# Router, experts and prologue of a fused test-time-training layer, laid out anew: expert tiles taken from the recurrence's tiles, router columns beside the learning rates, own banks for two groups' rows, zero products in TensorE's waits

## The chip, the cores and the metric

The kernel runs on one core of a Trainium2 chip. The metric is the device time of one execution in microseconds, as the median of several runs; lower is better. Engines are named as the profile does: PE is TensorE, DVE is VectorE, ACT is ScalarE, POOL is GpSimd, SP the queue that issues most transfers.

## The reference

A float32 input x of 4 sequences (B) of 256 tokens with 256 channels is normalised, and feeds two branches. The attention branch is a recurrence over minibatches of 16 tokens with 32 heads of 8 channels; the other is a router with eight experts of which each token takes two. The output is x + attention * silu(experts).

```python
xn = _layernorm(x)
# attention: q, k, v projections; learning rates eta; then for each of 16 minibatches, per head:
Z1 = xk @ W1_s + b1_s
grad = _ln_fused_l2_bwd(Z1, xv - xk, ln_w, ln_b)
Attn1 = jnp.tril(xq @ xk.swapaxes(-1, -2))
b1_bar = b1_s - jnp.tril(eta_mb) @ grad
Z1_bar = xq @ W1_s - eta_mb * Attn1 @ grad + b1_bar
W1_new = W1_s - (last_eta * xk).swapaxes(-1, -2) @ grad
b1_new = b1_s - jnp.sum(last_eta * grad, axis=-2, keepdims=True)
out = xq + _ln(Z1_bar, ln_w, ln_b)
# after the scan: s = _ln(out, post_norm) @ o_w.T
# experts: logits = xn @ router_gate.T; the two best of 8, weights by softmax over the two
h = up * silu(gate);  y = sum over the two experts of weight * (h @ expert_down[e])
return x + s * silu(y)
```

## The kernel before

The order of every engine's work is written out by hand, and semaphores join the engines. The 256 tokens of a sequence are cut into eight groups (NG) of 32; a group takes the same 32 tokens of all four sequences, so it has 128 rows, one tile of `x_bt` and of `xn`. Two minibatches of 16 tokens make a group.

The recurrence runs on DVE, `minibatch(j, ring, m)`. Its steps are serial: the product L755 and the sum L766 (scores of the keys), small steps to the variance `sxx`, a square root that ACT makes (`step_std`, one table load and two short instructions), the reciprocal L790, more small steps, the product L816 and the sum L821, and the new weights L824. Between them stand `fill(0)`, `fill(1)` and `fill(2)`, places in which DVE does other work: in `fill(0)` of a group's first minibatch it transposes the rows of the next group (L695, L691, L699) out of a PSUM bank.

PE makes the rows of the next group (`tile(j, 0)`: keys, L990, and targets, L996), four score tiles per group (`tile(j, 1)` to `tile(j, 4)`, L1020), the start of a group's outputs with the saved weights (`group_start`, L1082) and their end (`group_end`, L1096), and the experts. All rows and all score tiles go through bank 2, and each waits until ACT or DVE has emptied it. `query_rows` (L1032) turns the queries back into rows; before the recurrence's outputs they serve in the tail.

The experts come in 32 slots (NS), four for each of eight tiles of 128 tokens (NF), two experts in a slot. `expert_slot(i)` on PE makes six products of 512 columns (L1049, a float32 split into a high and a low half, `splits`), the transposes of slot i-1 (L1058) and the down products of slot i-2 (L1068). ACT applies silu and the token's weight `wexp` (L482, L484) and copies the transposes (L490); POOL multiplies the two (`hidden_product`, L323). `SLOTS[j]` says how many slots stand in group j, and `FIRST_HALF[j]` how many of them ACT does ahead of the second square root of the group (`step_std(2 * j + 1)`). What is left after group 7 stands in the tail. An expert tile is 128 consecutive tokens of one sequence; ACT copies `xnT` into that order, `xnL` (L555), and the router's logits are separate products (L1166) on it. `route_gap` (DVE, L714 to L720, the last a small CAST) and `route_weights` make `wexp` from them.

`upper_half(n)` on DVE (L838) masks the high half of a split into `top`, `high_half(n)` on ACT rounds it, `lower_half(n)` on POOL subtracts (L357).

In the tail the outputs of a half (four groups) are normalised by DVE with ACT's square roots (`half_out_rows`, `half_normalise`), transposed by PE (`post_channels`, L1116), scaled by ACT (`post_rows`, L530), multiplied with `wo` by PE (`project`, L1122), gated by DVE (`gate_rows`, L905), and x is added by POOL (L351) ahead of the last transfers. POOL's `half_scale(1)` (L332) stands behind the product of the tail's first slot, and its result is what the second half's outputs are made from.

## Time and profile before

| | us |
|---|---|
| median of 3 runs | 272.28 (270.37 to 272.70) |
| the profiled execution | 271.35 |
| its span in the trace | 269.6 |
| PE busy | 221.2 (82%) |
| DVE busy | 209.3 (78%) |
| ACT busy | 140.4 (52%) |
| POOL busy | 125.1 (46%) |

The span is what the trace covers; 1.75 us lie around it. All times below are from the start of the span. Busy shares are means over stages with different limits: the page's chain of work gives PE 38%, DVE 34%, ACT 12% and issue 7% of the span, so no single engine bounds the kernel. The granted clock of PE is on one of two levels, 0.50 (1.2 GHz) and 1.00 (2.4 GHz).

### The profile page before, as it was taken

How to read it: one execution, taken by the hardware profiler on the slowest of the kernel's cores; microseconds unless marked ns; L12 is line 12 of the kernel's file. 1: busy time of each engine (PE TensorE's matmuls, PEld its weight loads, DVE VectorE, ACT ScalarE, POOL GpSimd, SP SyncE). 2: the span in 40 equal slices, each digit the busy share in tenths (PEclk: the TensorE clock that was granted, in tenths of full speed). 3: DMA queues.
4: the chain of work that ended last, by engine and by line, in shares of the span. 5: the costliest groups of instructions: out<-in, count | busy, mean ns of one | idle time of the engine just before them, and what ended most of it. 6: DMA issues, size and time to landing. Idle time of an engine off the chain costs nothing.

```text
span 269.6 us, 5132 instructions
## 1 busy us (share of the span) xinstructions
PE 221.2 (82%) x1780; PEld 163.4 (61%) x1780; DVE 209.3 (78%) x546; ACT 140.4 (52%) x300; POOL 125.1 (46%) x158
## 2 busy tenths in 40 slices
PE   6678896797499996997399954994999889994893
PEld 4434663484368774776277633783778667873772
DVE  1989993299995999699939985959496996597852
ACT  2432546655063573575047508470477455869392
POOL 2343399449266464283136313635372262413344
PEclk9658869595758999999779977797799959999798
DMA  6982001100001200300120021000200024000013
GB/s 212 423 306 79 3 0 40 44 2 0 0 2 22 68 0 2 85 2 0 15 71 0 2 57 28 2 0 7 78 1 2 7 78 156 4 2 1 1 39 118
DMA packets 21833, 13.22 MB, mean 49 GB/s; under 512 B 10544, under 2 KB 20144, under 8 KB 21296
## 3 DMA queue, kind: packets, MB, share of 16 engines
q1 hardware_dynamic: 21376, 12.10, 14.6%
q10 hardware_dynamic: 432, 0.80, 1.1%
q8 instruction: 14, 0.23, 0.4%
q14 instruction: 11, 0.09, 0.1%
HBM read 11.02 MB, written 1.84 MB: 48 GB/s over the span
## 4 chain that ended last, share of the span: by engine, by line
PE 38%; DVE 34%; ACT 12%; issue 7%; POOL 4%; DMA 2%; DVEq 0%; POOLq 0%; SPq 0%; ACTq 0%
PE bank L1049 14%; PE bank L1068 6%; PE bank L1020 5%; DVE pr L816 5%; DVE dW L821 4%; POOL xn L300 3%; DVE bank L766 3%; ACT L497 3%; DVE pr L755 3%; DMA x_bt<-in_x_bt 2%; PE bank L1082 2%; PE bank L983 2%; PE bank L975 2%; PE bank L1058 2%; DVE mif L720 2%
## 5 line engine op out<-in xcount | busy, mean ns | idle before, releaser
L323 POOL TENSOR_TENSOR hh<-gate,upw 128x256 f32<-128x256 f32 x32 | 24.6, 771 | 57.3 <-ACT upw L484 57.2
L1020 PE MATMUL bank<-xqm,xkT 32*32 32x128 f32 x512 | 24.8, 317 | 28.1 <-DVE QP L699 15.1
L268 POOL TENSOR_TENSOR A<-A,mask 128x256 f32<-128x256 f32 x32 | 23.4, 733 | 39.6 <-ACT A L467 39.6
L1020 PEld LDWEIGHTS bank<-xqm,xkT 32*32 32x32 f32 x512 | 14.0, 119 | 38.4 <-DVE QP L699 15.5
L1068 PE MATMUL bank<-down,hT 128*128 128x256 f32 x128 | 37.1, 418 | 0.0
L467 ACT ACTIVATE A<-bank,one 128x256 f32<-128x256 f32 x32 | 15.1, 472 | 41.4 <-PE bank L1020 41.4
L1049 PE MATMUL bank<-gup_hi,xnL_hi 128*128 128x512 f32 x64 | 33.6, 525 | 0.6 <-issue 0.6
L1049 PE MATMUL bank<-gup_hi,xnL_lo 128*128 128x512 f32 x64 | 29.0, 453 | 0.0
L1049 PE MATMUL bank<-gup_lo,xnL_hi 128*128 128x512 f32 x64 | 28.9, 451 | 0.0
L1068 PEld LDWEIGHTS bank<-down,hT 128*128 128x128 f32 x128 | 25.0, 217 | 2.4
L482 ACT ACTIVATE gate<-bank 128x256 f32<-128x256 f32 x32 | 12.4, 386 | 25.3 <-PE bank L1049 25.2
L790 DVE RECIPROCAL bank<-sv 128x32 f32<-128x32 f32 x16 | 5.7, 358 | 23.7 <-ACT sv L473 23.4
L755 DVE TENSOR_TENSOR pr<-KT,bank 128x1152 f32<-128x1152 f32 x16 | 21.6, 1347 | 0.3
L766 DVE TENSOR_REDUCE bank<-pr 128x128 f32<-128x1152 f32 x16 | 21.3, 1331 | 0.2
L816 DVE TENSOR_TENSOR pr<-KP,bank 128x1152 f32<-128x1152 f32 x15 | 20.3, 1353 | 0.5
L821 DVE TENSOR_REDUCE dW<-pr 128x72 f32<-128x1152 f32 x15 | 20.3, 1350 | 0.5
L484 ACT ACTIVATE upw<-bank,wexp 128x128 f32<-128x128 f32 x64 | 19.9, 369 | 0.0
L1049 PEld LDWEIGHTS bank<-gup_hi,xnL_hi 128*128 128x128 f32 x64 | 13.9, 218 | 9.1 <-issue 5.6
L482 ACT ACT_TABLE_LOAD x15 | 19.2, 1283 | 0.3
L497 ACT ACT_TABLE_LOAD x15 | 19.2, 1283 | 0.3
L1096 PEld LDWEIGHTS bank<-sgpad,A 128*32 128x32 f32 x512 | 16.9, 113 | 2.7 <-issue 2.7
L1058 PE MATMUL bank<-small,hh 128*128 128x128 f32 x64 | 14.1, 306 | 5.2 <-POOL hh L323 5.2
(151 smaller groups left out, 494.7 us busy)
## 6 DMA issues: line engine op xcount, KB each, us to landing
wblk<-w_blocks SPq DMA_DIRECT2D x8, 512.0 KB, 4.1
sgpad<-in_gup SPq DMA_DIRECT2D x1, 1024.0 KB, 8.6
G<-in_gup SPq DMA_DIRECT2D x1, 1024.0 KB, 10.5
down<-in_down SPq DMA_DIRECT2D x1, 1024.0 KB, 13.2
xkT<-in_x_tok SPq DMA_DIRECT2D x1, 1024.0 KB, 4.9
out<-G SPq DMA_DIRECT2D x4, 256.0 KB, 2.5
wkv<-in_wkv ACTq DMA_DIRECT2D x1, 512.0 KB, 4.8
x_bt<-in_x_bt SPq DMA_DIRECT2D x1, 512.0 KB, 7.1
```

The source lines that it names most:

```text
L268: pool.tensor_tensor(scores, scores, mask_bc, ALU.mult).then_inc(S_["masked"], 1)
L323: pool.tensor_tensor(hh[:, i % 2, :, :], gate[:, i % 2, :, :], upw[:, i % 2, :, :], ALU.mult).then_inc(S_["h"], 1)
L482: act.activation(gate[:, i % 2, :, :], bk[:, :, 0, :], ACT.Silu).then_inc(S_["gact"], 1)
L484: act.activation(upw[:, i % 2, r, :], bk[:, r, 1, :], ACT.Copy, scale=wexp[:, f, 2 * e + r:2 * e + r + 1]).then_inc(S_["gact"], 1)
L497: act.activation(warm[:, n:n + 1], eps[:, :], ACT.Sqrt)
L755: v.tensor_tensor(pr1[:, :].rearrange("p (t d c) -> p t d c", d=HD, t=K), kt.unsqueeze(2).broadcast_to([P, K, HD, C1]), W.rearrange("p (d ...
L766: v.tensor_reduce(x_ps, pr1[:, :].rearrange("p (a c) -> p a c", c=C1), AX.X, ALU.add).then_inc(chain, 1)
L816: v.tensor_tensor(pr2[:, :].rearrange("p (d c t) -> p d c t", c=C1, d=HD), kp.unsqueeze(1).broadcast_to([P, HD, C1, K]), sg.unsqueeze(2).b ...
L821: v.tensor_reduce(dW[:, :], pr2[:, :].rearrange("p (a t) -> p a t", t=K), AX.X, ALU.add).then_inc(S_["sg"], 1)
L1020: ins = pe.matmul(bk[32 * b:32 * b + 32, P * hf:P * hf + P], xkT[32 * q:32 * q + 32, hf, j, GT * b:GT * b + GT], xqm[32 * q:32 * q + 32, j ...
L1049: ins = pe.matmul(bank[4 + i % 2][:, :], x[:, k, b, P * u:P * u + P].bitcast(F32R), w[:, k, 2 * e:2 * e + 2, :].rearrange("p e i -> p (e i ...
L1068: ins = pe.matmul(bank[7][:, 0:HS], hT[:, i % 2, r, :], down[:, 2 * e + r, :], start=(e == 0 and r == 0), stop=(e == 3 and r == 1))
```

## The change

- An expert tile is now a recurrence tile (the 128 rows of group f). The splits are made from `xnT` itself; the copies into `xnL` and the second input layout (`x_tok`) are gone. An output tile now needs the rows of all four sequences, so `project` waits for the whole half of `post_rows`.
- The router's eight columns stand beside the 32 of the learning rates (`wlrt`, 40 columns); the products L1166 are gone, and `route_gap` stands ahead of group 1.
- The rows of group 1 go to bank 6 and are made early, straight from `xnT`; those of group 2 go to bank 5, ahead of the query products. `query_rows` uses banks 4 and 6.
- `upper_half(1)` moves into `fill(2)` of group 0, `route_weights` and `upper_half(2)` into `fill(1)` of group 1's first minibatch. `lower_half` is cut into four instructions.
- The statistics of tiles 1 to 3 move behind the start of the recurrence; POOL adds the bias to group 0's targets ahead of normalising them. The first tile's transfer is in two halves on two queues.
- PE multiplies a zero tile 7 times at the start (5 before), 3 times ahead of group 0's targets and 10 times behind them.
- `SLOTS` and `FIRST_HALF` change: group 1 has four slots in place of three, groups 6 and 7 four in place of five, the tail four in place of three.

```diff
-FIRST_HALF = [0, 3, 2, 3, 3, 3, 4, 4]
-SLOTS = [0, 3, 4, 4, 4, 4, 5, 5]
+FIRST_HALF = [0, 2, 2, 3, 3, 3, 3, 3]
+SLOTS = [0, 4, 4, 4, 4, 4, 4, 4]
...
             def lower_half(n):
-                full, _, lo = splits[n]
-                pool.wait_ge(S_["top"], n + 1)
-                pool.tensor_tensor(lo.bitcast(F32R), full, top, ALU.subtract).then_inc(S_["split"], 1)
+                full, hi, lo = splits[n]
+                pool.wait_ge(S_["hi"], n + 1)
+                for c in range(0, 2048, 512):
+                    pool.tensor_tensor(lo[:, c:c + 512].bitcast(F32R), full[:, c:c + 512], hi[:, c:c + 512],
+                                       ALU.subtract).then_inc(S_["split"], 1)
+            bias_targets(0)
             normalise_input(1, 4, 2)
-            bias_targets(0)
...
                 act.wait_ge(S_["yTp"], f + 1)
-                if f >= 2:
-                    act.wait_ge(S_["o"], f - 1)
...
+            act.wait_ge(S_["hi"], 2)
+            scores_out(0, 1)
+            step_std(2)
+            high_half(2)
+            scores_out(0, 2)
+            scores_out(0, 3)
+            query_rows(0)
+            scores_out(0, 4)
+            queries_out(1)
+            query_rows(1)
             scores_out(1, 1)
-            step_std(3)
...
-            input_stats("x_a", 1, 4)
             v.wait_ge(S_["wkv"], 16)
...
                     targets_by_token(0, bank[5][:, 0:256]).then_inc(S_["pair0T"], 1)
+                    input_stats("x_a", 1, 4)
                 elif i == 1:
+                    input_rstd(1, 1, 4)
...
                 else:
+                    upper_half(1)
                     rates_to_pairs(1, 1, NG)
...
             gradients_out(0)
-            upper_half(1)
+            route_gap()
             v.wait_ge(S_["sig"], 2)
-            group(1, 1, route_gap, route_weights)
+            def routes_and_inputs():
+                route_weights()
+                upper_half(2)
+            group(1, 1, routes_and_inputs)
...
-                if i == 1 and j + 1 < NG:
+                if i == 1 and 1 < j < NG - 1:
                     pe.wait_ge(S_["pair_done"], j + 1)
...
             def project(f):
-                pe.wait_ge(S_["yT"], 2 * (f + 1))
+                pe.wait_ge(S_["yT"], 8 * (f // B + 1))
...
             rates(0, 1)
+            keep_busy(3)
             pe.wait_ge(S_["wt"], 1)
             target_rows(0, bank[5][:, 0:256]).then_inc(S_["pair0"], 1)
+            keep_busy(10)
             xn_channels((2, 4), 1, 4)
             pe.wait_ge(S_["xnTc"], 3)
+            pe.wait_ge(S_["pair0T"], 1)
+            key_rows(1, bank[6][:, 0:256])
+            target_rows(1, bank[6][:, 256:512]).then_inc(S_["pair"], 1)
             channels(wk, (0, 1), 0, "kch")
+            xn_channels((2, 4), 4, 8)
             pe.wait_ge(S_["kchc"], 2)
-            tile(0, 0)
+            pair_rows(2, bank[5]).then_inc(S_["pair"], 1)
```

The order of instructions moves at three places that matter below. On PE, from group 0's last scores to group 1's first, before (L990 and L996 are the rows of group 2, L975 the query products, L1166 the router's):

```order
L1020 MATMUL bank2<-xqm,xkT 32x128 x8
L990 MATMUL bank2<-small,xkT 128x128 x2
L996 MATMUL bank2<-wt,xnT 128x256 x2
L975 MATMUL bank0<-xnT,wq 128x512 x2
L975 MATMUL bank1<-xnT,wq 128x512 x2
L1166 MATMUL bank6<-wrt,sgpad 128x8 x16
L1032 MATMUL bank4<-small,xqT 128x128 x4
L1032 MATMUL bank5<-small,xqT 128x128 x4
L1020 MATMUL bank2<-xqm,xkT 32x128 x8
```

The same place on PE after the change (L1027 scores, L980 query products, L1042 query rows, L1093 the start of group 0's outputs):

```order
L1027 MATMUL bank2<-xqm,xkT 32x128 x8
L980 MATMUL bank0<-xnT,wq 128x512 x2
L980 MATMUL bank1<-xnT,wq 128x512 x2
L1042 MATMUL bank4<-small,xqT 128x128 x4
L1042 MATMUL bank6<-small,xqT 128x128 x4
L1027 MATMUL bank2<-xqm,xkT 32x128 x8
L1093 MATMUL bank0<-wblk,xqT 32x16x8 x4
L1093 MATMUL bank1<-wblk,xqT 32x16x8 x4
L1027 MATMUL bank2<-xqm,xkT 32x128 x16
```

The rows of group 2 and the router's products left this stretch, and the group start moved ahead of the first expert slot.

On ACT, before, around the square root of group 1's second minibatch (`sv`, L473; L467 copies a score tile, L482 is the first slot's silu):

```order
L566 ACTIVATE s12<-gap 128x8
L567 ACTIVATE s12<-gap 128x8
L497 ACT_TABLE_LOAD
L497 ACTIVATE warm<-eps 128x1
L467 ACTIVATE A<-bank2,one 128x256
L473 ACTIVATE sv<-sxx,eps 128x16
L467 ACTIVATE A<-bank2,one 128x256
L482 ACT_TABLE_LOAD
L482 ACTIVATE gate<-bank4 128x256
```

On ACT, after, up to that square root (`sv`, L480). The square root of the first minibatch and the rounding `high_half(2)` (L469) stand ahead of group 0's second score tile, and between that and the piece shown are its three last score tiles, the query copies and the query rows; the first row shown is three score tiles of group 1 (L489 and L491 are the slots' silu and weight, L504 the table load):

```order
L474 ACTIVATE A<-bank2,one 128x256 x3
L489 ACT_TABLE_LOAD
L489 ACTIVATE gate<-bank4 128x256
L491 ACTIVATE upw<-bank4,wexp 128x128 x2
L474 ACTIVATE A<-bank2,one 128x256
L489 ACTIVATE gate<-bank5 128x256
L491 ACTIVATE upw<-bank5,wexp 128x128 x2
L497 COPY hT<-bank6 128x256
L504 ACT_TABLE_LOAD
L504 ACTIVATE warm<-eps 128x1
L480 ACTIVATE sv<-sxx,eps 128x16
```

The second square root now stands behind seven score tiles, all query copies and two expert slots; before, the first slot came behind it.

On DVE, before, between the two minibatches of group 0 and group 1 (L838 masks the second split):

```order
L816 TENSOR_TENSOR pr2<-KP,bank3 128x1152
L687 STREAM_TRANSPOSE eta<-bank7 128x224
L821 TENSOR_REDUCE dW<-pr2 128x72
L824 SCALAR_TENSOR_TENSOR bank3<-dW,ntok,bank3 128x72
L859 STREAM_TRANSPOSE sgT<-bank3 128x8x32
L838 TENSOR_SCALAR x_bt<-G 128x2048
L755 TENSOR_TENSOR pr1<-KT,bank3 128x1152
```

On DVE, after, the same place (L832 masks the second split, L708 to L714 are `route_gap`):

```order
L810 TENSOR_TENSOR pr2<-KP,bank3 128x1152
L832 TENSOR_SCALAR A<-G 128x2048
L680 STREAM_TRANSPOSE eta<-bank7 128x224
L815 TENSOR_REDUCE dW<-pr2 128x72
L818 SCALAR_TENSOR_TENSOR bank3<-dW,ntok,bank3 128x72
L852 STREAM_TRANSPOSE sgT<-bank3 128x8x32
L708 MAX mx<-bank7 128x8 x8
L710 TENSOR_TENSOR gap<-mx 128x8
L712 MAX_INDEX mi<-mx,bank7 128x8 x8
L714 CAST mif<-mi 128x16
L749 TENSOR_TENSOR pr1<-KT,bank3 128x1152
```

The mask moved ahead of the rates, and the router's steps came in from group 1.

## Rows read from the trace of the kernel before

**Rows 1.** DVE, timeline (start us, us, line, what, [idle before <-releaser]).

```profile
37.04 0.41 DVE L687 STREAM_TRANSPOSE eta<-bank 128x224 f32<-128x224 f32 x1
...
41.06 1.33 DVE L755 TENSOR_TENSOR pr<-KT,bank 128x1152 f32<-128x1152 f32 x1
...
52.04 0.45 DVE L695 STREAM_TRANSPOSE KP<-bank 128x256 f32<-128x256 f32 x1 [9.44 <-PE bank L996]
...
62.84 0.68 DVE L714 MAX8 mx<-bank 128x8 f32<-128x8 f32 x8
...
65.07 4.36 DVE L720 CAST mif<-mi 128x16 f32<-128x16 uint32 x1
...
75.15 0.35 DVE L790 RECIPROCAL bank<-sv 128x32 f32<-128x32 f32 x1
...
85.24 0.45 DVE L695 STREAM_TRANSPOSE KP<-bank 128x256 f32<-128x256 f32 x1 [2.73 <-PE bank L996]
...
89.71 0.36 DVE L790 RECIPROCAL bank<-sv 128x32 f32<-128x32 f32 x1
```

**Rows 2.** PE, timeline, groups 0 to 2 of the recurrence, same columns.

```profile
1.10 4.30 PE L961 MATMUL bank<-pe_warm 128*128 128x256 f32 x10 [1.10 <-POOL pe_warm L270]
...
31.06 5.08 PE L983 MATMUL bank<-wlr,xnT 128*128 128x32 f32 x28 [0.77 <-issue]
...
49.61 0.69 PE L990 MATMUL bank<-small,xkT 128*128 128x128 f32 x2 [1.41 <-ACT A L467]
...
51.80 4.06 PE L975 MATMUL bank<-xnT,wq 128*128 128x512 f32 x8
...
55.70 3.63 PE L1166 MATMUL bank<-wrt,sgpad 128*128 128x8 f32 x32
...
60.74 1.08 PE L1020 MATMUL bank<-xqm,xkT 32*32 32x128 f32 x16
...
91.07 1.93 PE L1082 MATMUL bank<-wblk,xqT 128*32 128x128 f32 x16
```

**Rows 3.** POOL, timeline, same columns.

```profile
64.77 3.95 POOL L382 TENSOR_TENSOR xqb<-xqb,small 128x1024 f32<-128x1024 f32 x2
```

**Rows 4.** Groups by line, whole trace: busy us, mean ns, idle before.

```profile
L838 DVE TENSOR_SCALAR x_bt<-sgpad 128x2048 uint32<-128x2048 uint32 x2 | 2.4, 1220 | 0.0
...
L462 ACT CAST gup_hi<-x_bt 128x2048 fp32r<-128x2048 f32 x2 | 3.8, 1896 | 0.0
```

**Rows 5.** ACT, timeline, groups 0, 6 and the tail.

```profile
44.43 0.47 ACT L467 ACTIVATE A<-bank,one 128x256 f32<-128x256 f32 x1 [0.76 <-PE bank L1020]
...
200.70 0.38 ACT L482 ACTIVATE gate<-bank 128x256 f32<-128x256 f32 x1 [1.08 <-PE bank L1049]
...
203.17 0.38 ACT L482 ACTIVATE gate<-bank 128x256 f32<-128x256 f32 x1 [1.00 <-PE bank L1049]
...
257.34 1.54 ACT L530 ACTIVATE yT<-bank,small 128x128 f32<-128x128 f32 x4
```

**Rows 6.** DVE, timeline: reciprocals that waited, groups 3, 4, 6 and 7.

```profile
113.69 0.36 DVE L790 RECIPROCAL bank<-sv 128x32 f32<-128x32 f32 x1 [2.34 <-ACT sv L473]
...
139.33 0.36 DVE L790 RECIPROCAL bank<-sv 128x32 f32<-128x32 f32 x1 [4.02 <-ACT sv L473]
...
206.08 0.36 DVE L790 RECIPROCAL bank<-sv 128x32 f32<-128x32 f32 x1 [2.32 <-ACT sv L473]
...
230.65 0.36 DVE L790 RECIPROCAL bank<-sv 128x32 f32<-128x32 f32 x1 [3.63 <-ACT sv L473]
```

**Rows 7.** Windows: PE, PEld, DVE, ACT, POOL busy (x), PEclk, DMA share, GB/s.

```profile
132.40:138.00 5.60, 5.60 (x28) 4.02 (x28) 2.88 (x9) 2.12 (x6) 1.42 (x2) 0.50 0.40 99
```

**Rows 8.** PE, timeline, the tail.

```profile
250.45 0.50 PE L1058 MATMUL bank<-small,hh 128*128 128x128 f32 x2 [4.59 <-POOL hh L323]
...
256.09 1.89 PE L1122 MATMUL bank<-wo,yT 128*128 128x256 f32 x8
...
261.33 4.08 PE L1122 MATMUL bank<-wo,yT 128*128 128x256 f32 x16
```

252 lines of the change are left out of this document (121 added, 131 removed).

## The prediction

> **What bounds the kernel now.** I read the page's chain of work first: PE 38%, DVE 34%, ACT 12%, issue 7%. It names no single engine, so I followed DVE's serial recurrence in its timeline and asked of each pause who ended it. Three places carry the time.
>
> The prologue. Group 0 ends with L687 at 37.04, and group 1's second product waits: DVE stands 9.44 us at L695, since the rows of group 2 come out of bank 2 behind group 0's scores; later a CAST takes 4.36 [rows 1]. PE's part is the row products at 49.61, the query products and the router's products [rows 2].
>
> The groups. In the second minibatch of a group the reciprocal L790 waits for ACT's `sv`, 2.34 us in group 3 and 4.02 in group 4 [rows 6]. ACT has it behind a slot's silu, and this behind PE. In the window from 132.40 PE is busy 5.60 of 5.60 at a granted clock of 0.50 [rows 7]: DVE, PE and ACT go round in one chain, and its pace is PE's clock level.
>
> The tail: slots, a PE wait of 4.59 for POOL's `hh`, then the projections [rows 8].
>
> **The change, part by part.** The sum is made against the profiled execution (span 269.6, 271.35 with what lies around), 0.9 below the median of 272.28; I carry the difference over to the median. All times are compared with the same step of before.
>
> *Start of group 1.* The rates of tiles 1 to 7 ended at 31.06 + 5.08 = 36.14 [rows 2]. Now group 2's rows and the query products stand ahead of them. Those took 55.70 - 49.61 = 6.1 [rows 2]. The query products had the upper level's pace already (8 records of 512 columns in 4.06, against 0.24 for 256 columns at 256.09, [rows 8]); the rows, 51.80 - 49.61 = 2.2, could halve to 1.1. PE's pause of 0.77 ahead of the rates [rows 2] is filled. So the rates end between 36.14 + 1.1 + 3.7 - 0.8 = 40.1 and 42.2. I take 40.2, the low end, because PE comes there from a dense stretch. L687 starts 3.2 later than before. From it to L755 lay 4.0, of which the mask (1.22, [rows 4]) and its wait are now ahead: 2.5 remain. `route_gap` comes in: L714 to L720 was 65.07 - 62.84 = 2.2 [rows 1], the CAST itself 0.1 with nothing to disturb it, and I add 0.4 for the rest of a POOL chunk. L755 of group 1: 40.2 + 2.5 + 2.2 + 0.1 + 0.4, rounded, is **45.3**, against 41.06: 4.2 late.
>
> *Group 1.* The wait of 9.44 is gone, as group 2's rows lie in their own bank. What is late instead is ACT. DVE's own steps are 52.04 - 9.44 - 41.06 = 1.5 to L695 and 89.71 - 85.24 = 4.5 to L790 [rows 1], with 1.2 for `route_weights` (estimated as long as the mask) and 1.2 for the mask [rows 4]: 8.4. ACT rounds the split for 1.9 [rows 4] and only then copies group 0's second score tile: 10.3 after L755. Before, from that copy (44.43, [rows 5]) to the end of group 1's first score tile (60.74 + 1.08, [rows 2]) lay 17.4. Out of it fall group 2's rows 2.2 (49.61 to 51.80), the router 3.6 [rows 2] and 0.7 of ACT's copies (estimate): 10.9 stay. Into it come, ahead of the second square root, `group_start` 1.9 [rows 2], two more score tiles with their copies 1.8 (1.08 for two tiles' products, [rows 2], 0.47 for a copy, [rows 5], and a semaphore between), two slots and a tile on PE and ACT 3.7 (a slot's pitch is 203.17 - 200.70 = 2.5 [rows 5]), and silu, transpose copy, table load and square root 2.9 (203.17 to 206.08, [rows 5, 6]): 10.9 + 1.9 + 1.8 + 3.7 + 2.9 = 21.2. The reciprocal of group 1's second minibatch then stands at 45.3 + 31.5 = 76.8 (75.15 before, [rows 1]). The next one, in the first minibatch of group 2, follows by 89.71 - 75.15 - 2.73 = 11.8 [rows 1] and a stall like group 3's 2.3 [rows 6], for group 2 now begins behind more slots: 91.0 against 89.71, **+1.3**. So 9.4 us of visible waiting are exchanged for about the same behind ACT.
>
> *Group 3.* It takes the form of group 4 of before, a PE gap followed by the lower clock: 4.02 for 2.34 [rows 6], **+1.7**. Groups 2, 4 and 5 keep their four slots and I let them stand.
>
> *Groups 6 and 7.* One slot fewer ahead of the second square root. In group 6 the wait of 2.32 goes entirely; in group 7 the slot's pitch, 2.5 of 3.63 [rows 5, 6]. A gain of 2.2 + 2.5, **-4.7**. Next in line is DVE itself.
>
> *Tail, one slot more.* PE waits for `hh` at 250.45 [rows 8], behind POOL's half scale. The added slot brings down products, six products, transposes and down products more. At the upper clock a slot is 2.5 [rows 5], at the lower about double, 4.9. PE comes out of a 4.59 pause, so I go near the long end: **+4.3**.
>
> *Projection.* A tile of it now needs all eight copies of its half. In the first half it starts at 257.34 + 1.54 = 258.9 [rows 5] where it started at 256.09 [rows 8]. In the second, copies and products alternated before; now all eight copies (0.8 for a pair, by 1.54 for four, [rows 5]) come first and then four projections at 0.95 each (1.89 for two tiles, [rows 8]), with no copy left beside them. Of the 3.1 of copies and 3.8 of projections, 2.5 overlapped before. The last product would end near 269.8, where it ended at 261.33 + 4.08 = 265.41 [rows 8], the other changes aside: **+4.4**, 2.8 of it the first half's late start, kept through the shared engines, the rest the lost overlap, less 0.9 that DVE's gating of the first half hid. Bounds: 3.1 if the copies overlap, 8 at the lower level, where the four projections take twice their 3.8; PE's row at 261.33 (16 records in 4.08, [rows 8]) has the upper.
>
> *At no cost.* The router's own products, the copies into `xnL`, the second input layout, the statistics moved behind the recurrence's start and POOL's earlier bias all shorten work beside the path. They'd gain under 1 us at the start and L687 would not see it, since it waits for the rates on PE. The cover is PE's work up to 40.2; if that were gone, the rates' wait would be DVE's own arrival, 38.4 (37.04 and a mask, [rows 1, 4]).
>
> *Zero products.* Before, 10 records took 4.30, 0.43 each [rows 2], against 1.89 for 8, 0.24 each, in the tail [rows 8]: the same 256 columns, so the lower level. Each zero product is two of them, 0.86. Seven at the start end near 7.1, ahead of the first input. Three ahead of group 0's targets take 2.6, ten behind take 8.6. The ten stand in front of `xn_channels`; the statistics of tiles 1 to 3 come late enough to hide most of it. Cost 0, bounds 0 and +1.8.
>
> The page "TensorE: Matmul & The Clock Gate" of the Trainium skill, section "Part 1: The HAM clock gate", says that the throttled state is the default and activity releases it. The row shows 4.30 us of zero products at the lower level. By the page the longer fill should hold the upper level into group 0; this is rival B.
>
> Sum: 1.3 + 1.7 - 4.7 + 4.3 + 4.4 = **+7.0**. Time 272.28 + 7.0 = **279.3**.
>
> **The rivals.** *A, the other sign.* The granted clock stays at 1.00 when PE resumes in groups 2 to 6 and in the tail. PE's gaps are shorter, for no bank-2 rows wait in group 1, and fewer slots crowd together. Then the lower-level waits become upper-level ones, 4.02 to 2.34: group 3's +1.7 goes and three more groups gain 1.7 each (5.1), the tail's slot is 2.5 for 4.3 (1.8). Group 1's chain gives 2.0 (most of one slot's 4.9 to 2.5), and the rates, 5.08 for 28 records of 32 columns, 0.5 (estimate). Together 11.1 below the forecast, which is 268.2. Against it: rows 7 show the lower level while PE has no gap at all [rows 7], so a dense PE alone did not lift it there. It decides as soon as more than two groups keep the upper level.
>
> *B, the clock only early.* The fill lifts groups 0 to 3, and the tail's slot is at the upper level too: 0.5 in the rates, 2.0 in group 1's chain, 1.7 in group 3, 1.8 for the slot, and 0.5 where the zero products themselves are shorter: -6.5, 272.8, no change. For it, that early PE has 20 zero products and few gaps; against it, the row of 4.30.
>
> *C, DVE held by POOL.* The CAST, 128x16, took 4.36 and ended at 69.43 [rows 1], while POOL ran its two additions from 64.77 to 68.72 [rows 3] and one more short one. A CAST that small is 0.1 otherwise, so DVE was held through both and more. If it is held through all four chunks of `lower_half(1)` (about 4.0, sized from POOL's 3.95 for the same 2048 columns, [rows 3]) and not the rest of one, +3.0: 282.3. For it, that nothing let DVE in between two additions.
>
> The page "SBUF — State Buffer", section "Who interferes with whom", of the Trainium skill says that whoever issues first has the shared pair for the whole instruction and the other fully blocks. By that rule the CAST would have been free at the end of the first addition, 66.8 by the rows; the row has 69.43, so this case disagrees. By the rule the wait is at most one chunk, about 1.0; by the row four.
>
> *That it does nothing* on its main point can't be, the order shows the rows moved; but a late ACT makes that equal, which is my forecast.
>
> **How the numbers follow.** About 1%, 2.7 us, is what a measurement of this kernel can tell from no change. Forecast 0.4, C 0.2: slower 0.6. B 0.2: the same. A 0.2: faster. The range goes from A, 268, to C with the zero products' upper bound, 282.3 + 1.8 = 284. Terms of opposite sign (the -4.7 and the +4.4) can each be off by 2 inside it.
>
> **What the profile after would show.** L749 (was L755) of group 1 near 45.3, with no wait at L689 (was L695); the reciprocal L784 of group 1's second minibatch near 76.8, waiting on ACT `sv` L480; group 3's wait near 4.0; groups 6 and 7 with waits under 1.2; the CAST L714 near 0.5 (4 under C); a PE pause at the transposes in the tail, another slot behind it at the lower level, and eight projections in one run at the very end, about 3.8 for the last four. Wrong would be: a reciprocal in group 1 without a wait, which gives back up to 9; clock 1.00 in the stretch of group 4 (A); groups 6 and 7 with waits as before, which takes 4.7 back.

## The result, and the profile after

| | before | after |
|---|---|---|
| median, us | 271.95 (4 runs, 270.37 to 272.70) | 278.99 (4 runs, 276.07 to 279.77) |
| ratio, 95% interval | | 1.0247 [1.0157, 1.0337] |
| profiled execution, its span | 271.35, 269.6 | 279.56, 277.8 |
| PE, DVE, ACT, POOL busy | 221.2, 209.3, 140.4, 125.1 | 214.2, 211.5, 138.3, 127.8 |

The change makes the kernel slower by 7.0 us in the medians, 8.2 in the spans. 7.0 was the prediction's sum. But the places are only partly those that it named, as the stages show. A ratio, here and below, leaves out executions more than 1.5% above a kernel's fastest, so it can lie below the ratio of the two medians.

The first look is at DVE's own milestones. Group 0 to 2 of the changed kernel, DVE's timeline (columns as in [rows 1]; L680 is L687 of before, L714 is L720, L749 is L755, L784 is L790):

```profile
38.33 0.42 DVE L680 STREAM_TRANSPOSE eta<-bank 128x224 f32<-128x224 f32 x1 [0.23 <-PE bank L988]
...
42.71 5.25 DVE L714 CAST mif<-mi 128x16 f32<-128x16 uint32 x1
...
47.99 1.36 DVE L749 TENSOR_TENSOR pr<-KT,bank 128x1152 f32<-128x1152 f32 x1
...
49.40 0.44 DVE L689 STREAM_TRANSPOSE KP<-bank 128x256 f32<-128x256 f32 x1
...
81.67 0.36 DVE L784 RECIPROCAL bank<-sv 128x32 f32<-128x32 f32 x1 [14.65 <-ACT sv L480]
...
96.88 0.36 DVE L784 RECIPROCAL bank<-sv 128x32 f32<-128x32 f32 x1 [3.58 <-ACT sv L480]
...
120.83 0.36 DVE L784 RECIPROCAL bank<-sv 128x32 f32<-128x32 f32 x1 [2.31 <-ACT sv L480]
...
210.85 0.36 DVE L784 RECIPROCAL bank<-sv 128x32 f32<-128x32 f32 x1
...
231.53 0.36 DVE L784 RECIPROCAL bank<-sv 128x32 f32<-128x32 f32 x1
```

The wait of 9.44 at group 2's rows is gone: the transpose at 49.40 waits for nothing. In its place there are 5.25 us in a CAST of 128x16 elements and a wait of 14.65 at the second reciprocal of group 1. Against [rows 1] the product L749 of group 1 comes 6.9 late (47.99 for 41.06), the second reciprocal 6.5 late (81.67 for 75.15), the first of group 2 7.2 late (96.88 for 89.71). Group 3 waits as before, 2.31 for 2.34, and group 4 too, 4.02 at 146.47 [rows 6]. The later reciprocals of groups 6 and 7 wait for nothing, where they waited 2.32 and 3.63 [rows 6]. So the recurrence's last reciprocal is at 231.53, only 0.9 behind the 230.65 of [rows 6]. The other 7.3 us come behind it.

The CAST is read beside POOL's timeline, group 0 (L355 is `lower_half`, L312 `masked_queries`, L265 a mask):

```profile
34.48 6.00 POOL L355 TENSOR_TENSOR gup_lo<-sgpad,gup_hi 128x512 fp32r<-128x512 f32 x4 [5.46 <-ACT gup_hi L469]
...
40.47 1.89 POOL L312 TENSOR_SCALAR xqm<-xqT,small 128x256 f32<-128x256 f32 x4
...
42.32 4.92 POOL L355 TENSOR_TENSOR gup_lo<-G,gup_hi 128x512 fp32r<-128x512 f32 x4
...
47.20 0.71 POOL L265 TENSOR_TENSOR A<-A,mask 128x256 f32<-128x256 f32 x1
```

POOL runs without a pause from 34.48 to 47.20 + 0.71 = 47.91. The CAST is issued at 42.71 and ends at 42.71 + 5.25 = 47.96. That is the picture of [rows 1] and [rows 3] again, where it ended at 69.43, behind additions that ended at 68.72 and a short mask that ended at 69.40.

ACT and PE from there to group 1 (L556 is the sigmoid of `gap`, L474 a score tile's copy, L480 the square root, L469 the rounding `high_half(2)`; on PE L1027 are score products, L980 query products):

```profile
44.05 0.46 ACT L474 ACTIVATE A<-bank,one 128x256 f32<-128x256 f32 x1
...
53.32 0.31 ACT L480 ACTIVATE sv<-sxx,eps 128x16 f32<-128x16 f32 x1 [8.81 <-DVE sxx L774]
...
56.15 1.90 ACT L469 CAST xn_hi<-x_bt 128x2048 fp32r<-128x2048 f32 x1 [2.53 <-DVE x_bt L832]
...
57.96 0.47 ACT L474 ACTIVATE A<-bank,one 128x256 f32<-128x256 f32 x1
...
81.35 0.29 ACT L480 ACTIVATE sv<-sxx,eps 128x16 f32<-128x16 f32 x1
...
35.08 3.21 PE L988 MATMUL bank<-wlrt,xnT 128*128 128x40 f32 x28
...
58.48 1.08 PE L1027 MATMUL bank<-xqm,xkT 32*32 32x128 f32 x16 [13.28 <-ACT A L474]
...
62.39 5.96 PE L980 MATMUL bank<-xnT,wq 128*128 128x512 f32 x8
...
70.05 0.64 PE L1027 MATMUL bank<-xqm,xkT 32*32 32x128 f32 x16
...
74.29 0.50 PE L1059 MATMUL bank<-gup_hi,xn_hi 128*128 128x512 f32 x1
```

ACT copies the first score tile at 44.05 and then stands 8.81 at the square root and 2.53 at the rounding. The second tile's copy is behind both, at 57.96, and PE waits 13.28 for it. This is the mechanism of the prediction's term for group 1 (ACT goes to the score tiles only behind the rounding). The query products behind it took 5.96, at a granted clock of 0.61 in the window from 62.4 to 68.3; before, they took 4.06 [rows 2].

The tail (PE L1068 are transposes of the slots, L1133 projections with `xqm` as `yT`; ACT L535 `post_rows`):

```profile
249.67 0.69 PE L1068 MATMUL bank<-small,hh 128*128 128x128 f32 x2 [4.60 <-POOL hh L320]
...
251.50 0.99 PE L1059 MATMUL bank<-gup_hi,xn_hi 128*128 128x512 f32 x1
...
261.28 5.41 PE L1133 MATMUL bank<-wo,xqm 128*128 128x256 f32 x16 [2.63 <-ACT xqm L535]
...
269.90 3.72 PE L1133 MATMUL bank<-wo,xqm 128*128 128x256 f32 x16 [2.19 <-ACT xqm L535]
...
259.75 1.48 ACT L535 ACTIVATE xqm<-bank,small 128x128 f32<-128x128 f32 x4
...
266.94 2.91 ACT L535 ACTIVATE xqm<-bank,small 128x128 f32<-128x128 f32 x8 [4.02 <-PE bank L1127]
```

The added slot's six products start at 251.50, at a granted clock of 0.50 in the window from 249.7 to 254.5. The first half's projections wait 2.63, start at 261.28 (256.09 in [rows 8]) and take 5.41, at a granted clock of 0.69; the second half's wait 2.19 behind eight copies of 2.91 in a row, start at 269.90, take 3.72 at 1.00 and end at 273.62. Before, they ended at 265.41 [rows 8].

### The profile page after: what moved, and what is told of

It reads as the page before. It is cut to its first block, busy times and chain, and to the rows that moved or that the text cites. A ratio compares the mean times of both kernels' runs of the same rounds, so it can differ in the third digit from the quotient of the medians.

```text
span 277.8 us, 5139 instructions
## 1 busy us (share of the span) xinstructions
PE 214.2 (77%) x1780; PEld 159.0 (57%) x1780; DVE 211.5 (76%) x546; ACT 138.3 (50%) x296; POOL 127.8 (46%) x173
## 3 DMA queue, kind: packets, MB, share of 16 engines
q1 hardware_dynamic: 21168, 12.03, 14.2%
## 4 chain that ended last, share of the span: by engine, by line
DVE 39%; PE 34%; ACT 14%; issue 7%; POOL 2%; DMA 2%; DVEq 0%; POOLq 0%; SPq 0%; ACTq 0%
PE bank L1059 10%; DVE dW L815 5%; DVE pr L810 5%; PE bank L980 5%; PE bank L1027 4%; DVE pr L749 4%; DVE bank L760 3%; ACT L504 3%; PE bank L1133 3%; PE bank L1079 3%; ACT upw L491 2%; DVE mif L714 2%; DMA small<-in_small 2%; ACT xqm L535 2%; PE bank L1107 2%
## 5 line engine op out<-in xcount | busy, mean ns | idle before, releaser
L1027 PE MATMUL bank<-xqm,xkT 32*32 32x128 f32 x512 | 22.9, 298 | 36.7 <-ACT A L474 20.0
L265 POOL TENSOR_TENSOR A<-A,mask 128x256 f32<-128x256 f32 x32 | 23.4, 735 | 47.8 <-ACT A L474 47.7
L1027 PEld LDWEIGHTS bank<-xqm,xkT 32*32 32x32 f32 x512 | 13.1, 113 | 46.4 <-ACT A L474 21.5
L474 ACT ACTIVATE A<-bank,one 128x256 f32<-128x256 f32 x32 | 15.1, 472 | 46.1 <-PE bank L1027 46.0
L784 DVE RECIPROCAL bank<-sv 128x32 f32<-128x32 f32 x16 | 5.7, 358 | 35.6 <-ACT sv L480 35.1
L1059 PE MATMUL bank<-gup_hi,xn_hi 128*128 128x512 f32 x64 | 32.5, 508 | 0.0
L1059 PE MATMUL bank<-gup_hi,xn_lo 128*128 128x512 f32 x64 | 28.0, 438 | 0.0
L1059 PE MATMUL bank<-gup_lo,xn_hi 128*128 128x512 f32 x64 | 27.9, 437 | 0.0
L489 ACT ACTIVATE gate<-bank 128x256 f32<-128x256 f32 x32 | 12.4, 387 | 23.5 <-PE bank L1059 23.4
L1068 PE MATMUL bank<-small,hh 128*128 128x128 f32 x64 | 14.1, 306 | 10.3 <-POOL hh L320 10.3
L749 DVE TENSOR_TENSOR pr<-KT,bank 128x1152 f32<-128x1152 f32 x16 | 21.6, 1348 | 0.3
L491 ACT ACTIVATE upw<-bank,wexp 128x128 f32<-128x128 f32 x64 | 20.0, 370 | 0.0
L1068 PEld LDWEIGHTS bank<-small,hh 128*128 128x128 f32 x64 | 9.6, 158 | 16.9 <-POOL hh L320 12.5
```

The lines of the kernel that those rows point to most:

```text
L489: act.activation(gate[:, i % 2, :, :], bk[:, :, 0, :], ACT.Silu).then_inc(S_["gact"], 1)
L491: act.activation(upw[:, i % 2, r, :], bk[:, r, 1, :], ACT.Copy, scale=wexp[:, f, 2 * e + r:2 * e + r + 1]).then_inc(S_["gact"], 1)
L749: v.tensor_tensor(pr1[:, :].rearrange("p (t d c) -> p t d c", d=HD, t=K), kt.unsqueeze(2).broadcast_to([P, K, HD, C1]), W.rearrange("p (d ...
L1027: ins = pe.matmul(bk[32 * b:32 * b + 32, P * hf:P * hf + P], xkT[32 * q:32 * q + 32, hf, j, GT * b:GT * b + GT], xqm[32 * q:32 * q + 32, j ...
L1059: ins = pe.matmul(bank[4 + i % 2][:, :], x[:, k, f, :].bitcast(F32R), w[:, k, 2 * e:2 * e + 2, :].rearrange("p e i -> p (e i)").bitcast(F32R),
L1068: ins = pe.transpose(bank[6][:, P * r:P * r + P], hh[:, (i - 1) % 2, r, :], ident)
```

## The experiments

The kernel before ran again beside each round of experiments; its median was 272.05 for experiments 1 to 4, 271.42 for 5 to 8 and 271.68 for 9 to 12. A time without a ratio stands beside that median. Each experiment has one trace, of one execution; where it is the longest or the shortest of its kernel's executions, the text says so.

**1. The CAST as another operation** (on the changed kernel).

```diff
-                link(v.tensor_copy(mif[:, :, :], mi[:, :, 0:2]), S_["rdve"], r0)
+                link(v.tensor_reduce(mif[:, :, :], mi[:, :, 0:2].unsqueeze(3), AX.X, ALU.max), S_["rdve"], r0)
```

> The changed kernel with one instruction exchanged: the CAST at the end of route_gap (L714, 5.25 us in the changed kernel's trace, 42.71 to 47.96) is made as a reduction over an axis of length one, with the same result. Theory H, DVE is held by POOL's run of four chunks of lower_half(1) (42.32 to 47.20) and the mask behind it: the reduction is not held, takes under 0.4 us, the first product of group 1 starts near 43.2 (47.99), and since ACT's rounding of the third split and all behind it hangs on DVE's steps of group 1, the reciprocal of group 1's second minibatch comes 4.8 earlier, near 76.9 (81.67), and the end too: ratio to before near 1.007. Rival R, group 1's end is set by PE and ACT work that doesn't hang on DVE: the product is early, the reciprocal stays within 1 us of 81.67, the ratio stays at 1.025. Rival S, the hold is no matter of this operation: the reduction takes over 4 us too, and nothing changes.

Measured: 275.49, ratio 1.0161 [1.0078, 1.0244]. The profiled execution, 279.20, is the longest of the four (the others 274.00 to 276.30). DVE's timeline of this kernel, then POOL's:

```profile
42.88 4.94 DVE L710 TENSOR_TENSOR gap<-mx 128x8 f32<-128x8 f32 x1
...
49.00 0.17 DVE L714 TENSOR_REDUCE mif<-mi 128x16 f32<-128x16 uint32 x1
...
49.20 1.35 DVE L749 TENSOR_TENSOR pr<-KT,bank 128x1152 f32<-128x1152 f32 x1
```

```profile
42.88 4.92 POOL L355 TENSOR_TENSOR gup_lo<-G,gup_hi 128x512 fp32r<-128x512 f32 x4
```

The reduction takes 0.17, but the product comes at 49.20 all the same. DVE is held at L710, the subtraction of the two maxima, 4.94 us, whose end at 47.82 is that of POOL's run (42.88 + 4.92 = 47.80). L710 stands ahead of the edited instruction, so the edit didn't move the hold there: in this execution DVE came to L710 1.5 us later than in the changed kernel's (42.88 for 41.36), at the moment when POOL's four chunks began. Experiment 2 shows the same with the CAST as it was. None of the three expectations is met as written. H is right that POOL holds DVE, wrong that exchanging the CAST is enough: the subtraction, with both inputs in SBUF, can be held in its place. Whether the reduction is free of the hold can't be read here, since POOL stood still at 49.00; experiment 8 shows it.

**2. ACT's score copies ahead of the first square root of group 1.**

```diff
-            step_std(2)
-            high_half(2)
             scores_out(0, 2)
             scores_out(0, 3)
             query_rows(0)
             scores_out(0, 4)
+            step_std(2)
+            high_half(2)
             queries_out(1)
```

> The changed kernel with ACT's order around group 1's first square root changed: score tiles 2 to 4 of group 0 and the first query rows are copied ahead of step_std(2) and high_half(2), as before, in the 8.81 us that ACT waits there. Theory Q, the queue of ACT costs it: PE's wait of 13.28 at group 0's third score tile goes, the query products of tiles 4 to 7 run near 49 to 53, and what then sets group 1's first score tile is POOL, whose lower_half(2) ends near 63 and masked queries near 65: that tile at 65 in place of 70.05, the second reciprocal of group 1 near 76.7 (81.67), the end 5 earlier, ratio near 1.006. Rival R, the second reciprocal is set by slots and not by the score tiles, or the granted clock falls in the new order and eats it: less than 1.5 us gained, ratio 1.02 or more.

Measured: median 274.26 against 272.05, executions from 269.17 to 278.18. The profiled one is the longest. In its trace the subtraction L710 is held for 5.05 (42.33 to 47.38), ACT's sigmoid of `gap` waits 4.02 for it and all copies behind it start only at 49.14. PE's timeline, and a window (columns as in [rows 7]):

```profile
65.82 1.08 PE L1027 MATMUL bank<-xqm,xkT 32*32 32x128 f32 x16 [3.38 <-POOL xqm L312]
...
66.83 3.62 PE L1093 MATMUL bank<-wblk,xqT 128*32 128x128 f32 x16
```

```profile
68.00:74.00 6.00, 5.41 (x46) 3.66 (x45) 2.55 (x1) 0.95 (x2) 3.49 (x5) 0.50 0.01 4
```

The first score tile of group 1 is at 65.82 as Q said, and waits for POOL's masked queries. But the second reciprocal is at 81.70: at the clock of 0.50 in the window from 68 the group start took 3.62 (1.94 in the changed kernel) and the score tiles 1.08 (0.64). In this trace both the theory and its rival hold, one after the other: 4.2 gained at the tile, all of it lost by the second reciprocal.

**3. POOL stands still for a moment after each chunk.**

```diff
                     pool.tensor_tensor(lo[:, c:c + 512].bitcast(F32R), full[:, c:c + 512], hi[:, c:c + 512],
                                        ALU.subtract).then_inc(S_["split"], 1)
+                    pool.wait_ge(S_["split"], 4 * n + c // 512 + 1)
```

> The changed kernel, the CAST as it is, but each chunk of lower_half on POOL waits until the one before has finished, so that POOL stands still for a moment after each. Theory G, DVE's CAST is held only as long as POOL's instructions follow each other without a pause, and gets in at the first pause: the CAST lasts under 1.5 us, the first product of group 1 starts near 44.2, ratio near 1.010. Rival K, it is held until POOL has nothing more to do in its queue, or the pause is too short: the CAST stays over 4.5 us, and the ratio at 1.025 or a little above.

Measured: 274.96, ratio 1.0146 [1.0067, 1.0226]. The profiled execution, 276.28, is the longest of the four. DVE's timeline and POOL's (with the added line L711 is the subtraction, L715 the CAST, L750 the product):

```profile
41.54 0.41 DVE L711 TENSOR_TENSOR gap<-mx 128x8 f32<-128x8 f32 x1
...
43.11 0.98 DVE L715 CAST mif<-mi 128x16 f32<-128x16 uint32 x1
...
44.13 1.35 DVE L750 TENSOR_TENSOR pr<-KT,bank 128x1152 f32<-128x1152 f32 x1
```

```profile
42.80 5.30 POOL L355 TENSOR_TENSOR gup_lo<-G,gup_hi 128x512 fp32r<-128x512 f32 x4
```

The CAST is issued in POOL's first chunk and ends at 44.09, one chunk on (5.30 / 4 = 1.3 from 42.80); the product starts at 44.13. G is right: 0.98 us in place of 5.25, paid with 0.4 us more of POOL for four chunks. The ratio is 0.010 below the changed kernel's, but the two intervals overlap: the trace shows the hold gone and the product 3.9 us earlier, the gain in time is not clear of the noise.

**4. Both 1 and 2 together.**

> The changed kernel with both edits, the reduction in place of the CAST and ACT's score copies ahead of the square root. By H and Q together the gains are both on one chain: the rounding of the third split near 51.4 to 53.3, POOL's lower_half(2) to 58.3 and masked queries to 60.1, group 1's first score tile near 60 (70.05), the second reciprocal of group 1 near 72 (81.67), the end 9 to 10 earlier, 269: ratio near 0.99. If they shift the same wait only once (rival), no more than 5 to 6 us come together: ratio 1.005.

Measured: 270.85, ratio 0.9974 [0.9923, 1.0024]. The median is near what H and Q promised, but the profiled execution (274.93) is not a witness for them: L710 is held there 5 us as in 1, the product at 49.01, the second reciprocal at 79.35. Against 2 its second reciprocal is 2.4 us earlier, with PE's clock at 0.85 for 0.50 in the stretch 68 to 74. Executions range from 268.81 to 277.81; experiment 7 shows two things that can make it so wide.

**5. The zero products of before** (5 at the start, none later).

```diff
-            keep_busy(7)
+            keep_busy(5)
...
-            keep_busy(3)
...
-            keep_busy(10)
```

> The changed kernel with the zero products of before: 5 at the start, none around group 0's targets. Theory Z, they cost nothing and give the upper clock level in the prologue (the changed kernel's rates of tiles 1 to 7 took 3.21 for 28 records, before 5.08): without them the products up to the rates are at the lower level again, the rates end some 3 us later than 38.29, and the second reciprocal of group 1 comes 2 to 3 later: ratio near 1.033. Rival N, the level there follows from the real products: nothing changes beyond 1 us, ratio 1.025. Rival P, the thirteen products in the way delayed the transposes: 1 to 2 us earlier, ratio 1.02.

Measured: median 276.09 against 271.42, executions from 272.94 to 279.54. PE's timeline of this kernel, the rates:

```profile
35.11 3.21 PE L988 MATMUL bank<-wlrt,xnT 128*128 128x40 f32 x28
```

The changed kernel had them at 35.08 for 3.21, the same. N is right in this pair of traces (279.54 here, the longest of the five, and 279.56): every product from the transposes at 18.8 to those of group 1, and each later reciprocal, is within 0.1 us, so the zero products neither cost nor gave anything on the path. The median is 2.9 below the changed kernel's; the executions of the two overlap (272.94 to 279.54, 276.07 to 279.77), and none of the short ones has a trace.

**6. The slots spread as before** (three in group 1, five in groups 6 and 7, three in the tail).

```diff
-FIRST_HALF = [0, 2, 2, 3, 3, 3, 3, 3]
-SLOTS = [0, 4, 4, 4, 4, 4, 4, 4]
+FIRST_HALF = [0, 2, 2, 3, 3, 3, 4, 4]
+SLOTS = [0, 3, 4, 4, 4, 4, 5, 5]
```

> The changed kernel with the expert slots spread as before (three in group 1, five in groups 6 and 7, three in the tail). By the prediction's terms the waits in groups 6 and 7 come back (2.3 and 3.6: 4.7 to 5.9 later), the tail has one slot less (3.2 earlier, measured 251.50 to 254.78), and group 1's slots are fewer behind its second square root (no change there, since two stand ahead of it in both): ratio near 1.030. Rival: the recurrence's delay in 6 and 7 lets the tail's other work catch up, so that the two cancel: ratio 1.025. Rival with the other sign: the tail gains more than the groups lose (the tail's slot is at the lower clock level and goes, the waits come back only in part): 1.015.

Measured: median 280.80 against 271.42. DVE's timeline, groups 6 and 7:

```profile
212.92 0.36 DVE L784 RECIPROCAL bank<-sv 128x32 f32<-128x32 f32 x1 [2.30 <-ACT sv L480]
...
234.44 0.36 DVE L784 RECIPROCAL bank<-sv 128x32 f32<-128x32 f32 x1 [0.95 <-ACT sv L480]
```

The waits are back, 2.30 and 0.95, and the last reciprocal is 2.9 later than in the changed kernel (231.53). From it to the span's end are 279.0 - 234.44 = 44.6 against 46.3, so the slot taken out of the tail returned 1.7. The slot itself was worth more: from the transposes behind POOL's `hh` to the first projection are 8.1 for 11.6. But with five slots in group 7 these transposes come 1.7 later behind the last reciprocal (19.8 for 18.1). The first expectation holds in direction, both terms smaller than given (3.3 of waits for 4.7 to 5.9, 1.7 of tail for 3.2). By the spans the new spread is worth 1.2 us.

**7. The tail: the first half's copies ahead of the second half's roots** (on the changed kernel).

```diff
             post_rows(1)
-            norm_o(1)
             post_rows(2)
             post_rows(3)
+            norm_o(1)
```

> The changed kernel with ACT's order in the tail changed: the last two post_rows of the first half ahead of the square roots of the second half (norm_o(1), a table load 1.28 and two roots). Theory T, PE's wait of 2.63 at the first projection is this table load: the first half's projections start near 259.2 in place of 261.28, and the second half's root comes 1.5 later (DVE's reciprocal 259.69 to 261.2), which ends no later than PE's projections: the end 1 to 2 us earlier, ratio 1.019. Rival: the second half hangs on the root and not on PE: the end 1.5 later, 1.030.

Measured: median 273.44 against 271.42, in two clusters: 269.88 and 270.66, 276.22 and 276.30. The profiled execution is the one of 270.66. PE's tail, and DVE and POOL at the CAST:

```profile
253.65 3.72 PE L1133 MATMUL bank<-wo,xqm 128*128 128x256 f32 x16 [0.84 <-ACT xqm L535]
...
260.90 3.72 PE L1133 MATMUL bank<-wo,xqm 128*128 128x256 f32 x16 [2.00 <-ACT xqm L535]
```

```profile
41.93 0.19 DVE L710 TENSOR_TENSOR gap<-mx 128x8 f32<-128x8 f32 x1
...
43.28 0.53 DVE L714 CAST mif<-mi 128x16 f32<-128x16 uint32 x1
...
43.84 1.35 DVE L749 TENSOR_TENSOR pr<-KT,bank 128x1152 f32<-128x1152 f32 x1
```

```profile
42.51 4.95 POOL L355 TENSOR_TENSOR gup_lo<-G,gup_hi 128x512 fp32r<-128x512 f32 x4
```

T is right: PE's wait at the projection is 0.84 for 2.63, and from the last reciprocal (225.59) to the end are 43.3 against 46.3, 3.0 less. But 1.7 of it is PE's clock: the first half's 16 projections took 3.72 at 1.00, where the changed kernel's took 5.41 at 0.69. About 1.3 is left for the edit, inside T's 1 to 2.

The other 5.9 us, up to the last reciprocal, are chance. Nothing of the prologue differs from the changed kernel, yet here the CAST takes 0.53: it gets in at a boundary between two of POOL's chunks (42.51 and a chunk of 1.24 is 43.75; it ends at 43.81), and the product starts at 43.84 in place of 47.99. The other two executions are 6.0 slower; they left no trace, so that the hold, 4.7 longer, and the clock in the tail, 1.7, make this up is argued. Shown is that the hold lasted 5.25 in one trace and 0.53 in another of the same prologue.

**8. The kernel before, with the reduction for the CAST** (the edit of 1).

> The kernel before with the CAST (4.36 us, 65.07 to 69.43, while POOL ran its additions) made as a reduction. Theory H: under 0.4 us, the second product of group 1 at 65.3 in place of 69.47, and the reciprocal behind it 4 earlier if ACT is free (it had waited 7.43 for that step's variance): the span 3 to 4 us shorter, ratio 0.986. Rival: the time comes back as a wait in group 2, where DVE then stands at the rows of group 3 or at the square root: ratio 0.995 to 1.0.

Measured: median 268.50 (268.08 to 270.24) against 271.42 (266.60 to 274.37); the four executions lie inside the range of the other seven, so the times alone don't show a gain. In the trace, of the shortest of the four, the reduction is at 65.93 and takes 0.17 while POOL's additions run from 65.61 to 69.55, the product follows at 66.14 (69.47 in before) and the span is 266.2 for 269.6. H is right here, since the subtraction (0.40, at 64.36) came ahead of those additions.

**9. The edits of 3 and 7 together.**

> The changed kernel with the two edits that each showed a gain: POOL stands still for a moment after each chunk of lower_half, and ACT makes the first half's last copies of post_rows ahead of the second half's square roots. Theory G with T: the hold of DVE behind POOL never lasts longer than one chunk, so the first product of group 1 starts near 44.1 in every execution, and from the last reciprocal to the end lie 43.3 (46.3 in the changed kernel): 272, ratio near 1.000. Rival, the hold comes back at another instruction: the product at 48 to 49, ratio 1.01.

Measured: ratio 0.9997 [0.9954, 1.0039], median 273.59 against 271.68 (12 executions, 270.49 to 275.67). In the trace the product is at 44.56, the subtraction 0.45 and the CAST 0.17. G holds in the trace. The time of 272 is only that of the shorter executions: five of the twelve lie between 270.49 and 271.33, the other seven between 273.07 and 275.67. The profiled one is of the longer kind, and T's 43.3 behind the last reciprocal are 45.7 there: the last projections are at the lower clock (16 records in 5.41, for 3.72 in 7), and the last reciprocal itself, at 228.15, had waited 1.17.

**10. With ACT's copies of 2 as well.**

> The same with ACT's copies of group 0's score tiles 2 to 4 and the first query rows ahead of group 1's first square root. Theory Q, without the hold ACT can now use its wait, and POOL's lower_half(2) and masked queries set group 1's first score tile near 61.5 where ACT's late copies set it near 66: the second reciprocal of group 1 4 us earlier than with the two edits alone, ratio near 0.985. Rival, the granted clock: in the run with the score copies alone PE's level was 0.50 in the window 68 to 74, where the changed kernel had 1.00, and the gain was gone; then under 1 us is gained, ratio 0.995 to 1.0.

Measured: ratio 0.9902 [0.9859, 0.9945], median 273.05 against 271.68 (12 executions, 268.13 to 276.42). The product is at 44.28, the first score tile of group 1 at 61.84, after 3.05 of waiting for POOL's `xqm`, and the second reciprocal at 75.10 (78.00 in 9, from a product 0.28 later). 2.6 us gained where Q said 4; the window from 62 to 68 is at 0.72. Seven of the twelve executions took 273.02 or more, so the median is not below that of the kernel before.

**11. With POOL's masked queries of group 1 ahead of `lower_half(2)`.** The whole edit on the changed kernel:

```diff
                     pool.tensor_tensor(lo[:, c:c + 512].bitcast(F32R), full[:, c:c + 512], hi[:, c:c + 512],
                                        ALU.subtract).then_inc(S_["split"], 1)
+                    pool.wait_ge(S_["split"], 4 * n + c // 512 + 1)
...
             mask_scores(0, 1)
-            lower_half(2)
             masked_queries(1)
+            lower_half(2)
...
             scores_out(0, 1)
-            step_std(2)
-            high_half(2)
             scores_out(0, 2)
             scores_out(0, 3)
             query_rows(0)
             scores_out(0, 4)
+            step_std(2)
+            high_half(2)
...
             post_rows(1)
-            norm_o(1)
             post_rows(2)
             post_rows(3)
+            norm_o(1)
```

> The same with POOL's masked queries of group 1 ahead of lower_half(2). If POOL is what group 1's first score tile waits for, it goes from 61.5 to near 57, the two slots wait for lower_half(2) near 61 and the second reciprocal of group 1 comes near 69 to 70: ratio near 0.975. If the slots behind lower_half(2) are the chain, nothing or up to 1.8 us is lost against the run without it, since the lower half ends 1.8 later.

Measured: 266.72 against 271.68, ratio 0.9819 [0.9775, 0.9864]; the fastest kernel of the study and faster than before beyond the interval. The profiled execution, 263.98, is the shortest of the six. PE's, ACT's and DVE's timelines, a window:

```profile
57.35 0.64 PE L1028 MATMUL bank<-xqm,xkT 32*32 32x128 f32 x16
...
69.68 0.29 ACT L481 ACTIVATE sv<-sxx,eps 128x16 f32<-128x16 f32 x1
...
70.01 0.36 DVE L785 RECIPROCAL bank<-sv 128x32 f32<-128x32 f32 x1 [6.78 <-ACT sv L481]
...
62.00:68.00 6.00, 3.98 (x33) 2.68 (x32) 1.23 (x4) 3.65 (x10) 6.00 (x9) 1.00 0.01 4
```

The first score tile is at 57.35 with no wait, PE is at 1.00 through 56 to 68, and the second reciprocal at 70.01, as expected: 11.7 earlier than in the changed kernel and 5.1 earlier than in the kernel before. The wait there is still 6.78.

This kernel is free of the long hold of DVE, and the kernel before is not. Against the kernel before with its own CAST exchanged (experiment 8, 268.08 to 270.24) this one, 263.98 to 267.79, is 1.8 us ahead in the medians, measured in another round.

**12. The kernel before, with the changed kernel's wait in the tail.**

```diff
-                pe.wait_ge(S_["yT"], 2 * (f + 1))
+                pe.wait_ge(S_["yT"], 8 * (f // 4 + 1))
...
-                if f >= 2:
-                    act.wait_ge(S_["o"], f - 1)
+                if f >= 4:
+                    act.wait_ge(S_["o"], f - 3)
```

(`yT` holds four tiles in place of two.)

> The kernel before with the changed kernel's wait in the tail alone: a projection waits for all eight copies of its half (yT holds four tiles in place of two). The prediction's term is +4.4. Theory P: the first half's projections start near 258.9 in place of 256.09, the second half's after eight copies in a row, the end 3 to 5 later, ratio 1.015. Rival: copies in a row, without waits between, are quicker, and PE's products catch up: under 1.5 us, ratio 1.004.

Measured: ratio 1.0140 [1.0086, 1.0194], 276.06 against 271.68. PE's tail:

```profile
251.33 0.50 PE L1058 MATMUL bank<-small,hh 128*128 128x128 f32 x2 [4.59 <-POOL hh L323]
...
259.76 3.72 PE L1122 MATMUL bank<-wo,yT 128*128 128x256 f32 x16 [2.63 <-ACT yT L530]
...
266.69 3.50 PE L1122 MATMUL bank<-wo,yT 128*128 128x256 f32 x15 [2.20 <-ACT yT L530]
```

The waits are 2.63 and 2.20, those of the changed kernel (2.63 and 2.19). From the last reciprocal (231.53) to the span's end are 274.6 - 231.53 = 43.1; before 269.6 - 230.65 = 38.9. P is right: the wait alone costs 4.1 us.

## Why the prediction was right, and where it was not

The time, 278.99 for 279.3, agrees better than its terms do. Point by point, against the step of the prediction:

- **Start of group 1, +4.2 forecast, +6.9 in the trace.** The rates ended at 35.08 + 3.21 = 38.29, 1.9 ahead of the 40.2: the rates themselves took 3.21 where 5.08 had been carried over. The stretch was at the upper clock level, and experiment 5 shows that the zero products had no part in that. The CAST, taken at 0.5, took 5.25. That was rival C, given 0.2 and +3.0 (by its own 4.0 in place of 0.5 it would have been +3.5): it came true in this execution (+4.7), and experiments 1, 3 and 7 show its mechanism, DVE held by POOL's uninterrupted run. Of the seven traces of this prologue without a pause on POOL, six have such a hold, 4.87 to 5.25 long (experiments 1, 2, 4, 5 and 6 and the changed kernel), and one, experiment 7, has 0.53. So 0.2 was too little for C, and what the sum took for granted, a CAST of 0.5, is the exception. (The start's terms add up to 45.4, not 45.3.)
- **Group 1, +1.3 at group 2's first reciprocal, 7.2 measured.** The mechanism was right: ACT's copies stand behind the root and the rounding, and the rows' own bank bought only a later wait. The sizes: from the product to the second reciprocal 33.7 for 31.5, on to group 2's first reciprocal 15.2 for 14.2 (its wait is 3.58 where 2.3 was taken). Of the first 2.2, 1.9 are the query products, which the sum carried over at the 4.06 of before and which took 5.96 at the lower level. With the 2.7 of the start that is the whole 5.9.
- **Group 3, +1.7 forecast, 0 measured.** The wait is 2.31 as before. Its form did not change to that of group 4: the clock was at 1.00 in the stretch 103 to 121. That the form exists shows in experiment 3, where the same reciprocal waits 4.02, at a clock of 0.53 in the stretch 113 to 119; what decides between the two is open. The prediction also put the waits of groups 3 and 4 in a group's second minibatch. By their places behind L755 they are in the first; only those of groups 6 and 7 (206.08, 230.65) are in the second. No term hung on this but the wrong +1.7.
- **Groups 6 and 7, -4.7 forecast, -5.9 measured.** Between the two reciprocals of group 6 lay 12.4 and now lie 10.4; in group 7 14.1 and now 10.2. Group 7's wait goes whole and not only by a slot's pitch of 2.5. Experiment 6 brings part of it back with the slots.
- **The tail's slot, +4.3 forecast.** The tail as a whole is 7.3 longer; experiment 12 gives 4.1 of it to the wait, which leaves 3.2. That is also what the slot costs between the transposes behind `hh` and the first projection: 261.28 - 249.67 = 11.6, against 259.76 - 251.33 = 8.4 in experiment 12, which has the same wait. It was at the lower level, as forecast (0.50). But two more parts cancel, and the prediction had neither: the transposes came 1.7 earlier behind the last reciprocal (18.1 for 19.8), and the first half's projections took 1.7 more at the lower clock (5.41 for 3.72). Experiment 6, 1.7 in all, shows the slot with the first of these.
- **Projection, +4.4 forecast, 4.1 by experiment 12.** Right, in both places, in the size and in what PE waits for.
- **Zero products, 0 forecast.** Right by experiment 5, in its trace. The rivals A and B rested on a gain of clock by them or by PE's shorter gaps; the upper level did appear in two of B's places, the rates and group 1 from 68 on (1.00), but the chain there was set by ACT and POOL, and group 3 did not change. In group 4's stretch, 137 to 144, the clock is 0.62, with the wait of 4.02 as before, so A did not come.

Against the forecast, then: group 1 +5.9 (rates -1.9, CAST +4.7, chain and wait 2.2 + 1.0, rounding), group 3 -1.7, group 5 -0.4 (its two waits are 0.27 and 0.21 shorter), groups 6 and 7 -1.2, tail -1.4. Together +1.2, which is how far the profiled execution's 8.2 lies above 7.0. The agreement of the time is partly chance: the hold, 4.7 that had a chance of 0.2, stands against the rates, group 3 and the tail, all forecast too long. That the change is slower, and that it is so in group 1 and in the tail, is not.

Experiments 10 and 11 show where the expected gain of the own banks went. Part of the 9.44 us of group 1 can be won, but the hold, ACT's order and POOL's order kept it: with the first two mended the second reciprocal is where it was before (75.10 for 75.15), with POOL's order as well it is 5.1 earlier. POOL's order was not changed alone. What stays open is which condition lets a DVE instruction in at a boundary of POOL's chunks in one execution and not in the next; the traces show both.

## What to carry to other kernels

When a wait is removed by giving data its own bank, look at the next in-order queue that serves the same consumer: here a square root and a rounding that wait for the late engine stood ahead of copies that did not need it, and both ACT's and POOL's orders had to change before the reciprocal behind them came earlier than in the kernel before. Keep small DVE instructions with both inputs in SBUF, and copies with a change of type, away from a long run of POOL instructions, or let POOL stand still once between them. A layout that makes an output tile need a whole half's copies pays for them (here 4.1 us) at the very end, where nothing hides it. And compare with the best form of the old kernel: exchanging one CAST there took the span from 269.6 to 266.2 in a trace.
